# Experts taken in the order of their token counts, whole weight rows for a partition, and three moves in the mamba layer

## The diff under test

The router ranks the experts by token count (ties by number) and writes the order into a small table. The expert block takes its experts from that table: the first 18 in the order get four tiles, the other 14 three. The second block, with the remaining rows, runs if the fullest expert has over 512 tokens or the nineteenth over 384. The synchronizing queue's rounds are unrolled and read each expert's number into a register; the other engines have one loop and two single rounds for each of the two tile counts. The expert weights are handed over with all rows of a partition behind one another. In mamba the first tap of the convolution goes from VectorE to ScalarE, the norm of the next sequence is spread over the four chunks (statistics in the first two, the rest in the last two), and the group root of a sequence's last chunk is taken after the next sequence's turned input is copied.

```diff
-COMMON = 4
+COMMON, LONG = 4, 18
...
@@ mamba, ScalarE
                                    ACT.Copy).then_inc(xT_ready, 1)
+                if not is_at(b, 0):
+                    group_root(b - 1, TPS - 1)
...
                         eng.activation(raw[:, m % 2, TAPS - 1:], ps[:, 2 + m % 4, :], ACT.Copy).then_inc(raw_ready, 1)
+
+                        eng.wait_ge(raw_ready, b * MT + m + 1)
+                        eng.activation(acc[:, m % 2, :], raw[:, m % 2, 0:SEQ], ACT.Identity, bias=cb[:, m:m + 1],
+                                       scale=cw[:, m, 0:1]).then_inc(tap_ready, 1)
...
-                group_root(b, TPS - 1)
...
             sequences(eng, sequence)
+            group_root(SEQS - 1, TPS - 1)
...
@@ mamba, VectorE
-                    eng.wait_ge(raw_ready, b * MT + m + 1)
-
-                    eng.wait_ge(xc_ready, b * MT + max(m - 1, 0))
-                    chain.done(eng.tensor_scalar(acc[:, m % 2, :], raw[:, m % 2, 0:SEQ], cw[:, m, 0:1], cb[:, m:m + 1],
-                                                 ALU.mult, ALU.add))
+                    eng.wait_ge(tap_ready, b * MT + m + 1)
...
-                    if c == NORM_AT and not is_at(b, SEQS - 1):
-                        norm(b + 1, chain)
+                    if not is_at(b, SEQS - 1):
+                        for t in ((0, 1), (2, 3), (), ())[c]:
+                            stats(b + 1, t, chain)
+                        for t in ((), (), (0, 1), (2, 3))[c]:
+                            normal(b + 1, t, chain)
...
@@ router, VectorE, after the last hidden_low and before the sums of the last sequence
+            def rank(chain):
+                eng.wait_ge(total_ps, 1)
+                number = iota[0:1, :]
+                key, place_, of_rank, full = (tot[:, j, :] for j in range(1, 5))
+                square = [1, EXPERTS, EXPERTS]
+                pairs = raw[2][0:1, 0:2, :].rearrange("p a (b j) -> p (a b) j", j=EXPERTS)
+                chain.done(eng.tensor_copy(tot[:, 0, :], ps[0:1, 2, 0:EXPERTS]))
+                chain.done(eng.scalar_tensor_tensor(key, tot[:, 0, :], float(EXPERTS), number, ALU.mult, ALU.subtract))
+                chain.done(eng.tensor_tensor(pairs, spread(key.unsqueeze(1), square), spread(key.unsqueeze(2), square), ALU.is_gt))
+                chain.done(eng.tensor_reduce(place_, pairs, AX_X, ALU.add))
...
+                chain.done(eng.tensor_tensor(full, pairs[:, LONG, :], tot[:, 0, :], ALU.mult))
...
+                eng.tensor_copy(order[:, :], of_rank)
...
@@ experts
-def experts(nc, io, cst, zi, dr, first, count, most=None, also=False):
+def experts(nc, io, cst, zi, order, dr, name, parts, most=None, also=False):
...
         def rounds(eng, one_round):
-
-            one_round(0)
-            with eng.Fori(1, ROUNDS - 1) as i:
-                one_round(i)
-            one_round(ROUNDS - 1)
+            for s, (lo, hi) in enumerate(BOUNDS):
+                one_round(lo, s)
+                if hi - lo > 2:
+                    with eng.Fori(lo + 1, hi - 1) as i:
+                        one_round(i, s)
+                if hi - lo > 1:
+                    one_round(hi - 1, s)
...
-                eng.dma_start(raw_g[:, :, :], io["w_gate"].rearrange("e (k p) f -> e p k f", p=P)[e]).then_inc(w_ld[0], 16)
+                eng.dma_start(raw_g[:, :, :], io["w_gate"][e]).then_inc(w_ld[0], 16)
...
+            def load_expert(i, s, q):
+                c, r, first = count(i, s), i * 2 + q, parts[s][2]
+                e = eng.value_load(order[0:1, bass.ds(r, 1)], min_val=0, max_val=EXPERTS - 1)
...
@@ the program
-        experts(nc, io, cst, zi, dr, 0, COMMON, also=True)
-        experts(nc, io, cst, zi, dr, COMMON, CAP // P - COMMON, most[0:1, 0:1])
+        experts(nc, io, cst, zi, order, dr, "e", [(LONG // 2, COMMON, 0), ((EXPERTS - LONG) // 2, COMMON - 1, 0)], also=True)
+
+        experts(nc, io, cst, zi, order, dr, "e4", [(LONG // 2, CAP // P - COMMON, COMMON),
+                ((EXPERTS - LONG) // 2, CAP // P - COMMON + 1, COMMON - 1)], most=most[0:1, 0:1])
...
@@ the inputs, laid out before the launch
-        "w_gate": a["L0_ffn_w_gate"], "w_up": a["L0_ffn_w_up"],
+        "w_gate": a["L0_ffn_w_gate"].reshape(EXPERTS, KD, P, F).swapaxes(1, 2),
+        "w_up": a["L0_ffn_w_up"].reshape(EXPERTS, KD, P, F).swapaxes(1, 2),
```

More of the change, by code:

```diff
@@ L325, in _, with stats, normal @@
         def _(eng):
[L326 to L341, removed]
+            def stats(b, t, chain):
+                if t == 0:
+                    eng.wait_ge(x0_ld, 16)
+                    if not is_at(b, 0):
+                        eng.wait_ge(x_ld, 16)
+                chain.done(eng.bn_stats(st6[:, t, :], xs[:, b * TPS + t, :]))
+                chain.done(eng.bn_aggr(mv[:, t, :], st6[:, t, :]))
+                if t == TPS - 1:
+                    eng.tensor_scalar(sd[:, 0, :], mv[:, :, 1], LN_EPS, None, ALU.add).then_inc(ln_var, 1)
+            def normal(b, t, chain):
+                if t == 0:
+                    eng.wait_ge(ln_sd, b + 1)
+                    chain.done(eng.reciprocal(sd[:, 2, :], sd[:, 1, :]))
+                eng.tensor_scalar(xn[:, t, :], xs[:, b * TPS + t, :], mv[:, t, 0:1], sd[:, 2, t:t + 1],
+                                  ALU.subtract, ALU.mult).then_inc(xn_ready, 1)
             def add_out(b, c):
@@ L443, in _ @@
             chain = Steps(eng, step)
-            norm(0, chain)
+            for t in range(TPS):
+                stats(0, t, chain)
+            for t in range(TPS):
+                normal(0, t, chain)
             chain.clear()
@@ L588, in mamba, with router @@
         clear_semaphores(nc, sems)
-def router(nc, io, xs, cst, tbl, zi, most, scattered, dr):
+def router(nc, io, xs, cst, tbl, zi, order, most, scattered, dr):
     with ExitStack() as ctx:
@@ L850, in place @@
                 eng.tensor_copy(scu[:, :], scf[:, :]).then_inc(slots_ready, 1)
+            def rank(chain):
[8 more added lines that the diff above has]
+                chain.done(eng.tensor_reduce(place_, pairs, AX_X, ALU.add))
+                chain.done(eng.tensor_tensor(pairs, spread(place_.unsqueeze(1), square), spread(number.unsqueeze(2), square),
+                                             ALU.is_equal))
+                chain.done(eng.tensor_tensor(full, pairs[:, LONG, :], tot[:, 0, :], ALU.mult))
+                chain.done(eng.tensor_tensor(pairs, pairs, spread(number.unsqueeze(1), square), ALU.mult))
+                chain.done(eng.tensor_reduce(of_rank, pairs, AX_X, ALU.add))
+                eng.tensor_copy(order[:, :], of_rank)
+                chain.done(eng.tensor_reduce(mx[0:1, 0, 0:1], tot[:, 0, :], AX_X, ALU.max))
+                chain.done(eng.tensor_reduce(mx[0:1, 1, 0:1], full, AX_X, ALU.add))
+                chain.done(eng.scalar_tensor_tensor(mx[0:1, 2, 0:1], mx[0:1, 1, 0:1], float(P), mx[0:1, 0, 0:1],
+                                                    ALU.add, ALU.max))
+                eng.tensor_copy(most[:, :], mx[0:1, 2, 0:1])
             def sequence(b, last):
@@ L863, in sequence @@
                 hidden_low(b, MS - 1)
+                if last:
+                    rank(chain)
                 for t in range(TPS):
@@ L887, in _ @@
             sequence(SEQS - 1, True)
[L889 to L892, removed]
         @block.tensor
@@ L942, in sequence @@
                     mm.then_inc(gu_ps, 1)
+                if last:
+                    eng.wait_ge(slots_ready, SEQS)
+                    eng.matmul(ps[:, 2, 0:EXPERTS], ones, C[:, 0, :], start=True, stop=True).then_inc(total_ps, 1)
                 for t in range(TPS):
@@ L971, in _, with sb, sem, tiles @@
             sequence(SEQS - 1, True)
-            eng.wait_ge(slots_ready, SEQS)
-            eng.matmul(ps[:, 2, 0:EXPERTS], ones, C[:, 0, :], start=True, stop=True).then_inc(total_ps, 1)
         stage.close()
         clear_semaphores(nc, sems)
-def experts(nc, io, cst, zi, dr, first, count, most=None, also=False):
+def experts(nc, io, cst, zi, order, dr, name, parts, most=None, also=False):
     with ExitStack() as ctx:
[L987 to L991, removed]
+        def sb(what, shape, dt=F32):
+            return ctx.enter_context(nc.sbuf_tensor(f"{name}_{what}", shape, dt))
+        def sem(what):
+            return ctx.enter_context(nc.semaphore(f"{name}_{what}"))
         CT = CAP // P
-        TR = 2 * count
-        ROUNDS = EXPERTS // 2
+        WIDE = max(c for _, c, _ in parts)
+        BOUNDS = [(sum(r for r, _, _ in parts[:j]), sum(r for r, _, _ in parts[:j + 1])) for j in range(len(parts))]
+        ROUNDS = BOUNDS[-1][1]
+        def tiles(i, s):
+            if isinstance(i, int):
+                return sum(2 * c * max(min(i, hi) - lo, 0) for (lo, hi), (_, c, _) in zip(BOUNDS, parts))
+            lo, c = BOUNDS[s][0], parts[s][1]
+            return i * (2 * c) + (tiles(lo, s) - 2 * c * lo)
+        def half_tiles(i, s):
+            if isinstance(i, int):
+                return tiles(i, s) // 2
```

(170 more changed lines are left out.)

117 lines of the change are left out of this document (59 added, 58 removed).

## The computation

```python
# layer 0, mamba (for each of 4 sequences)
zxbcdt = layernorm(x) @ W_in.T
z, xBC, dt = split(zxbcdt)                      # 1024, 1536, 16
xBC = silu(conv_b + sum(xp[:, k:k + l] * conv_w[:, k] for k in range(4)))
y = chunked_scan(x, dt, A, B, C, D) * silu(z)
y = y * rsqrt(mean(y * y over groups of 128) + eps) * norm_weight
x = x + y @ W_out.T

# layer 0, 32 experts, top 6 of each of 2048 tokens, capacity C = 768 rows
pos = running count of the token's expert        # its row in the expert's list
valid = pos < C
ye[e] = (silu(xe[e] @ w_gate[e]) * (xe[e] @ w_up[e])) @ w_down[e]   # 512 -> 352 -> 512
x = x + sum over the six (weight * ye[expert, pos]) + shared_expert(x)
```

## The kernel as it stood

| what | value |
|---|---|
| median of 3 runs | 3050.64 us (3045.11 to 3050.65) |
| the profiled execution's own time | 3046.72 us |
| its span | 3044.8 us |
| TensorE matmul busy | 2806.1 us (92%) |
| VectorE busy | 1582.8 us (52%) |
| ScalarE busy | 1180.1 us (39%) |
| GpSimd busy | 831.7 us (27%) |
| hardware DMA queue q1 | 138764 packets, 219.19 MB |
| software DMA queue q0 | 31744 packets, 67.23 MB |
| expert tiles run | 128, all in the first block |

### Its profile

The page is one execution under the profiler, slowest core; times in us unless marked ns, Lnnn a source line. Parts: engine busy times, 40 slices in busy tenths (PEclk is TensorE's granted clock), DMA queues, the critical chain, the costliest instruction groups (busy, mean ns, idle before and its releaser), DMA issues. The chain is left out here.

```text
span 3044.8 us, 40509 instructions
## 1 busy us (share of the span) xinstructions
PE 2806.1 (92%) x14290; PEld 2187.4 (72%) x14290; DVE 1582.8 (52%) x2957; ACT 1180.1 (39%) x2353; POOL 831.7 (27%) x878
## 2 busy tenths in 40 slices
PE   7889988899699969999999999689999999999798
PEld 3655646556477769999999999677787777777554
DVE  6655656556544334444444444246666656666432
ACT  3323222223222134444444444245555555555311
POOL 0422314224144334444444444210111101011000
PEclk9989989899699989999999999899999999999899
DMA  5000000000200067787777777453223222230000
GB/s 203 1 1 1 1 0 0 0 1 1 72 28 28 28 202 210 177 215 184 203 198 183 202 190 209 86 214 106 88 100 109 98 85 97 98 111 28 28 25 31
DMA packets 172763, 292.27 MB, mean 96 GB/s; under 512 B 31820, under 2 KB 81740, under 8 KB 172588
## 3 DMA queue, kind: packets, MB, share of 16 engines
q1 hardware_dynamic: 138764, 219.19, 21.6%
q0 software_dynamic: 31744, 67.23, 10.8%
q10 hardware_dynamic: 2128, 4.19, 0.4%
HBM read 223.36 MB, written 70.55 MB: 97 GB/s over the span
## 5 line engine op out<-in xcount | busy, mean ns | idle before, releaser
L1293 PE MATMUL e_ps<-e_w_hi,e_x_hi 128*128 128x352 f32 x1024 | 352.4, 344 | 0.0
L1294 PE MATMUL e_ps<-e_w_lo,e_x_hi 128*128 128x352 f32 x1024 | 332.5, 325 | 0.0
L1295 PE MATMUL e_ps<-e_w_hi,e_x_lo 128*128 128x352 f32 x1024 | 331.2, 323 | 0.0
L1600 ACT ACTIVATE t_pr<-t_ps,t_nb,t_rs 128x128 f32<-128x128 f32 (+3 forms) x256 | 157.0, 617 | 260.9 <-DVE t_nb L1717 260.8
L1124 POOL DMA_INDIRECT x_rows<-e_yo,e_idxa x128 | 201.6, 1575 | 36.2 <-POOL e_idxa L1123 36.2
L1174 ACT ACTIVATE e_x_hi<-e_ps 128x512 fp32r<-128x512 f32 x128 | 76.7, 599 | 317.4 <-PE e_ps L1286 317.4
L1294 PEld LDWEIGHTS e_ps<-e_w_lo,e_x_hi 128*128 128x128 f32 x1024 | 194.1, 190 | 0.0
L1293 PEld LDWEIGHTS e_ps<-e_w_hi,e_x_hi 128*128 128x128 f32 x1024 | 194.1, 190 | 0.0
L1295 PEld LDWEIGHTS e_ps<-e_w_hi,e_x_lo 128*128 128x128 f32 x1024 | 193.3, 189 | 0.0
L1851 PE MATMUL t_ps<-t_w_hi,t_x_hi 128*128 128x512 f32 (+1 forms) x512 | 182.1, 356 | 7.2 <-ACT t_qr L1565 5.6
L1911 PE MATMUL t_ps<-t_kT,t_qT 128*128 128x512 f32 (+3 forms) x512 | 177.3, 445 | 2.7 <-issue 2.7
(11 more groups left out here) (300 smaller groups left out, 6680.4 us busy)
## 6 DMA issues: line engine op xcount, KB each, us to landing
t_w_hi<-att_hi SPq DMA_DIRECT2D x32, 1024.0 KB, 5.1
t_w_lo<-att_lo SPq DMA_DIRECT2D x32, 1024.0 KB, 7.3
e_raw_g<-in_w_gate SPq DMA_DIRECT2D x32, 704.0 KB, 4.3
e_raw_u<-in_w_up SPq DMA_DIRECT2D x32, 704.0 KB, 4.3
e_raw_d<-in_w_down SPq DMA_DIRECT2D x32, 512.0 KB, 4.3
e_a_raw<-in_w_att SPq DMA_DIRECT2D x16, 640.0 KB, 10.5
att_hi<-e_a_hi SPq DMA_DIRECT2D x16, 640.0 KB, 6.2
att_lo<-e_a_lo SPq DMA_DIRECT2D x16, 640.0 KB, 8.2
```

The costliest lines, as they stand in the source:

```text
L1293: eng.matmul(out, hi, w_hi[w][:, q, k, :], start=(k == 0), stop=False)
L1294: eng.matmul(out, hi, w_lo[w][:, q, k, :], start=False, stop=False)
L1295: mm = eng.matmul(out, lo, w_hi[w][:, q, k, :], start=False, stop=(k == ks - 1))
L1600: ins = eng.activation(pr[:, (g * NU + u) % PRS, k * w:(k + 1) * w], ps[:, (g * NU + u) % 2, k * w:(k + 1) * w], ACT.Exp, bias=nb[:, c:c + 1],
```

## On the chip

Change in run time: -4.3%.

The changed kernel takes 2919.38 us (median of 4 runs, 2910.78 to 2922.16) against 3049.23 us for the kernel before (4 runs, 3045.11 to 3050.65): ratio 0.9573, 95% interval 0.956 to 0.9585, so 129.9 us less by the medians. The two profiled executions have spans of 3044.8 and 2920.1 us, 124.7 us apart; what follows divides those.

The account below looks back on a forecast made before the run. The prediction took TensorE to bound the expert stage. From 3050.6 us it took 94 for tiles, 25 for the group root and 6 for the norm, and added 4 for ranking and rounds: 2930 us, range 2908 to 2962.

Parts of the forecast that it names:

- 14 fewer tiles in the expert stage: Expert stage: 114 tiles in place of 128, at 6.70 us each on TensorE's path, take away 94 us.
- ScalarE's group root: Mamba: moved behind the copies of the turned input, it removes most of TensorE's 27.4 us of waits: 25 us.
- The norm in four pieces: Mamba: spreading the norm over the four chunks gives another 6 us, an estimate.
- The first tap on ScalarE: Mamba's convolution: moving the tap gives nothing, as the projection paces it at 3.43 us against VectorE's 2.88 us.
- The charge of 4 us: Router and expert rounds: 4 us added for ranking, loading an expert's number on the queue and twice as many unrolled rounds.
- The new weight layout: Expert weight loads: longer runs work against a DMA share rising to an estimated 0.8 to 0.87; no time of its own.
- no new wait: Expert stage: despite a DMA share of 0.8 to 0.87 with three-tile experts, no new wait was expected.
- The forecast's way to a slower kernel: Experts: nineteenth largest over 384 tokens, second block runs, 78 tiles, about 520 us, kernel about 3450 us; unlikely, slower 0.05.

## Looking back

### Why the prediction held, and where its terms were off

The forecast was 2930 us (2908 to 2962); the kernel takes 2919.38 us against 3049.23 before, ratio 0.9573.

**The main cause is 14 fewer tiles in the expert stage.** Once its first rows are there, TensorE is busy all of that stage at full clock (300 us of 300 in a stretch, granted clock 1.00), so a tile costs the pace of its 40 instructions: 5.97 per us before, 5.95 to 5.98 after. The forecast took 6.70 us from a stretch with 1792 instructions in 300 us and 14 x 6.70 = 94 us. The stage fell from 855.9 to 762.6 us, 93.3 less, at 6.69 us for a tile in both kernels. With all other parts of the change kept and four tiles given back to every expert, the stage took 856.7 us and the kernel 3016.27 us, 96.9 more than the changed kernel's median.

**Second cause: ScalarE's group root no longer stands ahead of the next sequence's input copies.** The forecast took 25 us, from three waits of TensorE that add up to 27.4 us. Moving the root alone made the kernel before 30.0 us faster (ratio 0.9899, 0.9882 to 0.9915), and mamba ended 31.1 us earlier. The mechanism was right, its size too small, because only the waiting was counted. The waits fell by 26.4 us, but the three stretches from a sequence's first turn to its convolution shrank by 36.6: in the one whose clock was read TensorE had been granted 0.65 of its full clock, now 0.89, and the 32 small matmul instructions there take 4.3 to 4.5 us in place of 7.0. The rest of mamba was 5.5 us longer in that execution. 2.3 us of it lie ahead of everything the move touches and 3.9 in one sequence, where three traces of one and the same mamba code differ by 2.9; whether the move itself costs anything there is open.

**The norm in four pieces: 6 us forecast, mis-sized.** Alone it gave 2.4 us by the medians (ratio 0.9989, 0.9979 to 0.9999), hardly told from nothing. The step that failed is that the 6 us were an estimate of the gain alone, with no cost set against it. The statistics stand ahead of the masking of the scores on VectorE, and TensorE now waits 14.0 us for that masking, against 16.5 us saved on the exponentials.

**The first tap on ScalarE: nothing forecast, nothing that can be told from zero found.** Alone its ratio was 0.9993 (0.9981 to 1.0005); channel tiles stayed 3.44 us apart, since the projection on TensorE sets them.

**The charge of 4 us for ranking, the register loads and the unrolled rounds was too high.** From the router's first turn to the first gate matmul took 296.0 us before and 296.4 after; the same stretch takes 295.6 to 297.7 us in three more traces with the old router code and 296.5 and 296.7 in two with the new, so no cost is seen. The ranking ran on VectorE from 1009.41 to 1017.19 us, 7.8 us, beside the last down projection, where in the kernel before VectorE idled 4.76 us before the first sum and 3.9 before each later one.

**The new weight layout was expected to hold the DMA share down; it doesn't.** The forecast of 0.8 to 0.87 for the DMA engines' busy share holds (0.84 and 0.87 in two stretches of three-tile experts), as does the forecast that no new wait comes in this stage, but with the old layout put back the share was the same 0.84 and 0.87, with 167,851 packets in place of 139,181, and the kernel took 2921.23 us. That term had no number in the sum, so nothing of the time rested on it.

**The forecast's way to a slower kernel**, a second block of 78 tiles because the nineteenth expert has over 384 tokens, did not happen with these inputs: the trace has 912 / 8 = 114 tiles and none of a second block. It stays a matter of the data, not of the kernel.

The parts add to 93.3 + 30.0 + 2.4 - 0.4 = 125.3 us (the stage for the experts, the medians for the two moves, the router's stretch), against 124.7 us between the two spans and 129.9 us between the medians. The 5.2 us between these last two are no more than repeated runs of one kernel differ by (5.5 us before, 11.4 after), and were not followed up. The forecast lies 10.6 us above the measured median, about half of it from the root. That it is no further off is in part luck: the norm gave 3.6 us less than was forecast, and the charge for the router was 3.6 us too high.

### What to carry to other kernels

Where TensorE has no idle time in a stage, count its instructions: work taken away there is worth exactly its share, and cheaper loads are worth nothing until some engine waits for them. Before moving an operation off a busy engine, see whether that engine's end releases anyone, and what the operation will stand ahead of in its new place: of the three moves in mamba, the root cleared a wait and made none, the norm cleared one and made another nearly as long, and the tap cleared none. Price a wait of TensorE from the whole stretch around it, not from the wait row alone, as the matmuls behind it may have run at the lower clock. And compare traces of one and the same code before laying a few microseconds to an edit.

### What the runs showed that was not expected

A wait of TensorE was worth more than its length. With the root moved, the stretch between two sequences shrank by 12.0 to 12.4 us at each of three places, where the waits had been 9.0 to 9.3 us.

The clock also differed over instructions that the move leaves as they were. In one sequence the three stretches behind the boundary were granted 0.94, 0.97 and 0.91 in place of 0.96, 1.00 and 0.95, with the same instructions, and took 3.5 us longer; in the other two sequences nothing of the kind is seen. Why is open.

ScalarE's first tap, with a scale and a bias for each partition, took 0.81 us for 128x512 where the plain copy of the same size took 0.60. The Trainium skill's page "ScalarE: Activation LUTs", under "What ACT_TABLE_LOAD costs", prices each such operand at about 93 ns, which would make an estimated 0.79 us out of the copy's 0.60; the trace is near that.
